# Cross-attention of a decoder's first layer rebuilt around pairs of heads

### Which function is being tuned?

```python
def _L0_xattn_ref(x, latents, mask, g_x, b_x, g_l, b_l, w_q, w_kv, w_out, g_o, b_o):
    H, DH = (8, 64)
    scale = DH ** (-0.5)
    xn = _ln(x, g_x, b_x)
    ln = _ln(latents, g_l, b_l)
    q = ln @ w_q
    kv_in = jnp.concatenate([xn, ln], axis=1)
    k, v = jnp.split(kv_in @ w_kv, 2, axis=-1)
    split = lambda t: t.reshape(t.shape[0], t.shape[1], H, DH).transpose(0, 2, 1, 3)
    q, k, v = (split(q) * scale, split(k), split(v))
    sim = jnp.einsum('bhid,bhjd->bhij', q, k)
    m = jnp.concatenate([mask, jnp.ones((B, Lq), dtype=bool)], axis=1)[:, None, None, :]
    sim = jnp.where(m, sim, -jnp.finfo(sim.dtype).max)
    attn = jax.nn.softmax(sim, axis=-1)
    out = jnp.einsum('bhij,bhjd->bhid', attn, v)
    out = out.transpose(0, 2, 1, 3).reshape(B, Lq, H * DH)
    return _ln(out @ w_out, g_o, b_o)

x = _layernorm(x + _L0_xattn_ref(ctx_1024, x, mask_BxS2_bf1, ...), axis=-1)
```

### Which lines change?

The scores are made once, with queries on the partitions. An item is one pair of heads with one tile of 128 queries; there are eight items for each sequence, 32 in all. The two heads of a pair have their 64 rows of q and k on rows 0 to 63 and 64 to 127 of TensorE (`tile_position`). The mask is added by a bfloat16 product into the same bank. VectorE takes the maxima of two heads at once, ScalarE the exponentials with their sums, TensorE turns the twelve 128x128 blocks of weights, ScalarE copies them to SBUF, and the products with v stand on two column tiles. The reciprocals of the sums are spread out by GpSimd, turned by TensorE, and multiplied in by VectorE. The stages of three items overlap (scores of n, turning of n-1, values of n-2), and the projections of the next sequence are spread over the items by the table `INPUTS`, through one bank. Loops over sequences are unrolled, and the semaphores of the items are shared with the feed-forward stage of the second layer, which has steps of the same kinds. The two constants for the spare rows go.

The added lines, cut (what they replace stands in the kernel above):

```diff
+def lasting(chip, name, names):
+    of = chip.lasting.get(name)
+    chip.lasting[name] = Steps(of.sem, names, of.begun + of.turn) if of else Steps(chip.stay.enter_context(chip.nc.semaphore(name)), names)
+    return chip.lasting[name]
...
+    KT, PAIRS = NK // P, H // 2
+    ITEMS, N = PAIRS * QT, B * PAIRS * QT
...
+        qT, kT, v = sb("qT", [P, 2, PAIRS, S]), sb("kT", [P, 2, PAIRS, NK]), sb("v", [P, 2, KT, H * DH])
+        p, pT = sb("p", [P, 2, 2, NK]), sb("pT", [P, 2, 2 * KT, P])
+        top, den, inv = sb("top", [P, 2, 2]), sb("den", [P, 2, 2]), sb("inv", [P, 2, 2])
+        spread, attT = sb("spread", [P, 2, 2, DH]), sb("attT", [P, 2, PAIRS, S])
+        mask_u8, mask, first_row = sb("mask_u8", [1, B, S2], U8), sb("mask", [P, B, S2], BF16), sb("first_row", [P, P], BF16)
...
+        INPUTS = [["z0", "z1"], ["q0", "q1"], ["y", "k0"], ["k1", "l0"], ["k2", "k3"], ["l1", "v0"], ["v1", "v2"], ["v3", "v4", "v5"]]
+        A0 = ["z0", "z1"] + KINDS + VALUES
+        BANK = lambda name, b: A0.index(name) % 8 if b == 0 else 7
+        SET = lambda n: 3 * (n % 2)
+        flat = lambda n: ps[:, SET(n):SET(n) + 3, :].rearrange("p a k -> p (a k)")
...
+            def spread_out(n):
+                eng.wait_ge(*inv_s.done(f"inv{n}"))
+                if n >= 2:
+                    eng.wait_ge(*pe_v.done(f"V{n - 2}"))
+                nc.gpsimd.tensor_copy(spread[:, n % 2, :, :], inv[:, n % 2, :].unsqueeze(2).to_broadcast([P, 2, DH])).then_inc(*spread_s.end(f"R{n}"))
...
+            def maxima(n):
+                eng.wait_ge(*pe_s.done(f"S{n}"))
+                nc.vector.tensor_reduce(top[:, n % 2, :], flat(n).rearrange("p (j k) -> p j k", j=2), AX.X, ALU.max, negate=True).then_inc(*top_s.end(f"top{n}"))
+            def inverses(n):
+                eng.wait_ge(*exp_s.done(f"X{n}"))
+                if n >= 2:
+                    eng.wait_ge(*spread_s.done(f"R{n - 2}"))
+                nc.vector.reciprocal(inv[:, n % 2, :], den[:, n % 2, :]).then_inc(*inv_s.end(f"inv{n}"))
+            def attended(n):
+                b, i = n // ITEMS, n % ITEMS
+                eng.wait_ge(*pe_v.done(f"V{n}"))
+                dst = attT[:, b % 2, i // QT, i % QT * P:(i % QT + 1) * P]
+                nc.vector.tensor_copy(dst, ps[:, 6, P:2 * P]).then_inc(*att_s.end(f"inv{n}"))
+                eng.wait_ge(*att_s.done(f"inv{n}"))
+                nc.vector.tensor_tensor(dst, ps[:, 6, 0:P], dst, ALU.mult).then_inc(*att_s.end(f"att{n}"))
...
+            for n in range(N + 2):
+                b, i = n // ITEMS, n % ITEMS
+                if n < N:
+                    maxima(n)
+                names = [k for k in (INPUTS[i] if b < B else []) if k[0] != "v" and (b + 1 < B or k == "y")]
+                for at, name in enumerate(names[:2] + [None] * (2 - len(names))):
+                    if name == "y":
+                        if b:
+                            out_copied(b - 1)
+                    elif name:
+                        kept(name, b + 1)
+                    if at == 0:
+                        if 1 <= n <= N:
+                            inverses(n - 1)
+                        if n >= 2:
+                            attended(n - 2)
+                if b + 2 < B:
+                    if i == 4:
+                        opened(b + 2)
+                    if i == 5:
+                        variances(b + 2)
+                    if i == 7:
+                        normed(b + 2)
+                if 1 <= b < B:
+                    for at, part in ((3, out_stats), (4, out_normed), (5, sum_stats), (6, sum_normed)):
+                        if i == at:
+                            part(b - 1)
...
+            def values(name, b):
+                eng.wait_ge(*pe_a.done(f"{name}_{b}"))
+                nc.scalar.activation(v[:, b % 2, int(name[1]), :], ps[:, BANK(name, b), :], ACT.Copy).then_inc(*val_s.end(f"{name}_{b}"))
+            def weights(n):
+                eng.wait_ge(*top_s.done(f"top{n}"))
+                if n >= 2:
+                    eng.wait_ge(*pe_t.done(f"T{n - 2}"))
+                for j in range(2):
+                    last = nc.scalar.activation(p[:, n % 2, j, :], flat(n)[:, j * NK:(j + 1) * NK], ACT.Exp, bias=top[:, n % 2, j:j + 1],
+                                                accum_out=den[:, n % 2, j:j + 1])
+                last.then_inc(*exp_s.end(f"X{n}"))
+            def turned(n):
+                eng.wait_ge(*pe_t.done(f"T{n}"))
+                if n >= 2:
+                    eng.wait_ge(*pe_v.done(f"V{n - 2}"))
+                for j in range(2):
+                    last = nc.scalar.activation(pT[:, n % 2, j * KT:(j + 1) * KT, :].rearrange("p i q -> p (i q)"), flat(n)[:, j * NK:(j + 1) * NK], ACT.Copy)
+                last.then_inc(*copy_s.end(f"c{n}"))
+            for name in VALUES:
+                values(name, 0)
+            for n in range(N + 1):
+                b, i = n // ITEMS, n % ITEMS
+                names = [k for k in (INPUTS[i] if b + 1 < B else []) if k[0] == "v"]
+                early = names[:1] if len(names) > 1 else []
+                for name in early:
+                    values(name, b + 1)
+                if n:
+                    turned(n - 1)
+                if n < N:
+                    weights(n)
+                for name in names[len(early):]:
+                    values(name, b + 1)
...
+            def inputs(name, b):
+                bank = ps[:, BANK(name, b), :]
+                at = A0.index(name)
+                if b == 0:
+                    if at >= 8:
+                        eng.wait_ge(*kept_s.done(f"{A0[at - 8].replace('z', 'kv')}_0"))
+                elif name == "z0":
+                    if b > 1:
+                        eng.wait_ge(*val_s.done(f"v{KT - 1}_{b - 1}"))
+                elif name == "k0" and b >= 2:
+                    eng.wait_ge(*close_s.done(f"y_{b - 2}"))
+                elif at > A0.index("v0"):
+                    eng.wait_ge(*val_s.done(f"{A0[at - 1]}_{b}"))
+                else:
+                    eng.wait_ge(*kept_s.done(f"{A0[at - 1].replace('z', 'kv')}_{b}"))
+                if name == "z0":
+                    eng.wait_ge(*open_s.done(f"zn_{b}"))
+                if name == "q0":
+                    eng.wait_ge(*kept_s.done(f"kv1_{b}"))
+                if name[0] == "z":
+                    tiles = range(CT) if name == "z0" else range(CT, KT)
+                    for i, kt in enumerate(tiles):
+                        last = nc.tensor.transpose(bank[:, i * P:(i + 1) * P], z[:, kt, :], chip.ident[:, :])
+                elif name[0] in "ql":
+                    g, wt = int(name[1]), wq if name[0] == "q" else wkv
+                    for i, c in enumerate((2 * g, 2 * g + 1)):
+                        last = nc.tensor.matmul(bank[:, i * S:(i + 1) * S], wt[:, c * P:(c + 1) * P], kvT[:, S2:NK], start=True, stop=True)
+                elif name[0] == "k":
+                    c = int(name[1])
+                    last = nc.tensor.matmul(bank, wkv[:, c * P:(c + 1) * P], kvT[:, 0:S2], start=True, stop=True)
+                else:
+                    i = int(name[1])
+                    last = nc.tensor.matmul(bank, kvT[:, i * P:(i + 1) * P], wkv[:, H * DH:2 * H * DH], start=True, stop=True)
+                last.then_inc(*pe_a.end(f"{name}_{b}"))
+            def scores(n):
+                b, c, q = n // ITEMS, n % ITEMS // QT, n % QT
+                if n % ITEMS == 0:
+                    eng.wait_ge(*kept_s.done(f"l1_{b}"))
+                if n == 0:
+                    eng.wait_ge(*val_s.done(f"v{KT - 1}_0"))
+                    eng.wait_ge(rows_set, 1)
+                if n >= 2:
+                    eng.wait_ge(*copy_s.done(f"c{n - 2}"))
+                at, half = SET(n), b % 2
+                for bank in (at, at + 2):
+                    nc.tensor.matmul(ps[:, bank, :], first_row[:, :], mask[:, b, :], start=True, stop=False)
+                def product(j, dst, lo, hi):
+                    rows = slice(DH * j, DH * j + DH)
+                    return nc.tensor.matmul(dst, qT[rows, half, c, q * P:(q + 1) * P], kT[rows, half, c, lo:hi],
+                                            start=(hi == NK), stop=True, tile_position=(DH * j, 0))
+                product(0, ps[:, at, :], 0, S2)
+                product(1, ps[:, at + 1, S:2 * S], S2, NK).then_inc(*pe_l.end(f"L{n}"))
+                product(1, ps[:, at + 2, :], 0, S2)
+                eng.wait_ge(*pe_l.done(f"L{n}"))
+                product(0, ps[:, at + 1, 0:S], S2, NK).then_inc(*pe_s.end(f"S{n}"))
+            def turned(n):
+                eng.wait_ge(*exp_s.done(f"X{n}"))
+                flat_p = p[:, n % 2, :, :].rearrange("p j k -> p (j k)")
+                for k in range(2 * KT):
+                    last = nc.tensor.transpose(flat(n)[:, k * P:(k + 1) * P], flat_p[:, k * P:(k + 1) * P], chip.ident[:, :])
+                last.then_inc(*pe_t.end(f"T{n}"))
+            def values(n):
```

(115 more changed lines are left out.)

293 lines of the change are left out of this document (74 added, 219 removed).

### What does the profiler show before the change?

How to read it: one execution, slowest core, us unless ns; L and a number is a source line. 1 busy time by engine, 2 the same in 40 slices (tenths; PEclk the granted TensorE clock), 3 DMA queues, 4 the chain that set the end, 5 groups by cost and what they waited for, 6 DMA issues and landing times. The chain is left out here.

```text
span 3071.8 us, 46013 instructions
## 1 busy us (share of the span) xinstructions
PE 2633.9 (86%) x15672; PEld 1550.6 (50%) x15697; DVE 1713.3 (56%) x3808; ACT 1201.6 (39%) x3124; POOL 1018.9 (33%) x860
## 2 busy tenths in 40 slices
PE   5979999856976799999899998999687797798898
PEld 2436766423544455555555555555444544454343
DVE  3445655344633777777777777777454322363333
ACT  1423222112520466666666666666242110154121
POOL 1010000010110777777777777778200000100000
PEclk8989999657966899999999999999887797799799
DMA  2100000000000000000000000000000010100010
GB/s 64 29 5 1 0 0 0 0 2 13 2 1 17 30 8 15 15 23 8 16 15 15 23 8 13 18 15 1 4 12 1 15 40 0 21 2 11 22 41 17
DMA packets 42403, 41.67 MB, mean 14 GB/s; under 512 B 6924, under 2 KB 31283, under 8 KB 42179
## 3 DMA queue, kind: packets, MB, share of 16 engines
q1 hardware_dynamic: 42178, 38.82, 4.8%
HBM read 33.23 MB, written 0.52 MB: 11 GB/s over the span
## 5 line engine op out<-in xcount | busy, mean ns | idle before, releaser
L2789 POOL TENSOR_TENSOR l1fb_p<-l1fb_p,l1fb_rden 128x640 f32<-128x640 f32 x192 | 240.8, 1254 | 261.6 <-DVE l1fb_rden L2856 261.6
L2781 POOL TENSOR_TENSOR l1fb_rinv<-l1fb_ssq,neghalf 128x8 f32<-128x8 f32 x192 | 315.4, 1642 | 8.4 <-DVE l1fb_ssq L2846 8.3
L2985 PE MATMUL ps<-l1fb_wqkv,l1fb_xs 128*128 128x512 f32 x576 | 298.3, 628 | 9.3 <-DVE l1fb_xs L2812 4.3
L2941 ACT ACTIVATE l1fb_p<-ps,l1fb_shift 128x128 f32<-128x128 f32 (+1 forms) x768 | 282.7, 393 | 0.3
L2851 DVE TENSOR_REDUCE l1fb_shift<-ps 128x4 f32<-128x640 f32 x192 | 157.8, 822 | 108.5 <-PE ps L3015 107.0
L2783 POOL TENSOR_TENSOR l1fb_qk<-l1fb_qk,l1fb_rinv 128x512 f32<-128x512 f32 x192 | 202.5, 1055 | 15.1
L2922 ACT ACTIVATE l1fb_sq<-ps 128x512 f32<-128x512 f32 x192 | 114.9, 598 | 177.1 <-PE ps L2985 164.1
L2941 ACT ACTIVATION_READ_ACCUMULATOR l1fb_p<-ps,l1fb_shift 128x1 f32 x768 | 168.9, 220 | 0.0
L3001 PE MATMUL ps<-ident,l1fb_qk 128*128 128x128 f32 x768 | 125.6, 286 | 39.3 <-DVE l1fb_attT L2865 29.8
L3015 PE MATMUL ps<-l1fb_kT,l1fb_qT 64*128 64x128 f32 (+1 forms) x1536 | 147.6, 311 | 0.0
L2839 DVE TENSOR_TENSOR l1fb_r<-ps,l1fb_turn_tab 128x256 f32<-128x256 f32 x384 | 142.9, 413 | 0.0
(11 more groups left out here) (720 smaller groups left out, 5853.0 us busy)
## 6 DMA issues: line engine op xcount, KB each, us to landing
l1fb_wqkv<-in_L_ffn_Wqkv SPq DMA_DIRECT2D x24, 256.0 KB, 2.7
l3f_w<-in_L_ffn_W SPq DMA_DIRECT2D x21, 256.0 KB, 3.1
l2f_w<-in_L_ffn_W SPq DMA_DIRECT2D x16, 256.0 KB, 3.0
l1fb_wqkv<-in_L_ffn_Wqkv SPq DMA_DIRECT2D x6, 512.0 KB, 4.3
l1fb_wo<-in_L_ffn_Wo SPq DMA_DIRECT2D x6, 512.0 KB, 3.9
l1fb_w<-in_L_ffn_W SPq DMA_DIRECT2D x6, 341.0 KB, 3.0
l3x_k<-l3x_k SPq DMA_DIRECT2D x8, 128.0 KB
l1fb_w<-in_L_ffn_W SPq DMA_DIRECT2D x6, 128.0 KB
```

The costliest lines, as they stand in the source:

```text
L2781: nc.gpsimd.tensor_tensor(w.rinv[:, u, :], w.ssq[:, u, :], chip.neghalf[:, 0:8], ALU.pow).then_inc(*w.unit_norm.end(f"rinv{u}"))
L2789: nc.gpsimd.tensor_tensor(p, p, w.rden[:, c, :, :].rearrange("p j q -> p (j q)").unsqueeze(2).to_broadcast([P, 2 * QT, SEEN]), ALU.mult)\
L2941: last = nc.scalar.activation(w.p[:, c % 4, j, q, 0:hi - lo], ps[:, SCORE_BANK(c) + j, lo:hi], ACT.Exp, bias=w.shift[:, c, j, q:q + 1], ac ...
L2985: nc.tensor.matmul(ps[:, PROJ_BANK(u), :], w.xs[:, x.odd, q * P:(q + 1) * P], w.wqkv[:, col:col + 512], start=True, stop=True)\
```

### What were the times without the change?

| | before |
|---|---|
| time, median of 3 (lowest to highest) | 3077.07 us (3064.59 to 3080.1) |
| the profiled execution: time | 3073.55 us |
| the profiled execution: span | 3071.8 us |
| PE busy | 2633.9 us (86%) |
| DVE busy | 1713.3 us (56%) |
| ACT busy | 1201.6 us (39%) |
| POOL busy | 1018.9 us (33%) |
| mean granted TensorE clock | 0.901 |
| the rewritten stage, first DVE instruction to first of the next stage | 176.2 to 571.2 us |

### What did the forecast say?

TensorE was taken to bound the stage: 24 items at 8.9 us and eight at 7.2 make 271 us, plus 48 not hidden, 319 against 395 before. That is 76 us less, so 3002 us, range 2965 to 3040.

### Faster or slower?

New time over old: 0.9605, so faster.

| | before | after |
|---|---|---|
| time, median | 3077.05 us (3064.59 to 3080.1, 4 runs) | 2948.21 us (2946.56 to 2969.41, 4 runs) |
| span of the profiled execution | 3071.8 us | 2945.1 us |
| rewritten stage: its first DVE instruction to the next stage's first matmul | 176.2 to 571.6, 395.4 us | 178.9 to 443.6, 264.7 us |
| PE busy in the stage | 362.4 us | 239.6 us |
| DVE busy in the stage | 219.9 us | 133.8 us |

The kernel is 129 us faster, a ratio of 0.9605 with a 95% interval of 0.9554 to 0.9656. The whole difference of the spans (126.7 us) lies in the stage, 130.7 us; what stands ahead of it is 2.7 us longer and what stands behind it 1.3.

The account below looks back on a forecast made before the run.

Parts of the forecast that it names:

- TensorE bounds the stage: Rewritten stage: TensorE is busy 90 of the 93.7 us between two sequences, so all 76 us saved are on the path.
- 7.0 us an item of masks, scores, turns and values: TensorE's sum for one item: mask 0.45, scores 1.5, twelve turns 2.6, turned reciprocals 0.2, values 2.2 us.
- the turns, put at 2.6 us: TensorE, each item: twelve turns take 2.6 us, summed at 1.67 ns a float32 column.
- The sum had 319: Whole stage: 271 us of items plus 48 us not hidden make 319 us, against 395 before.
- The values, put at 2.2 us: TensorE, each item: value products take 2.6 us in series, 2.2 with paired tiles overlapping in part.
- The scores, put at 1.5 us: TensorE, each item: 1536 score columns take 2.6 us in series, 1.3 fully together, 1.5 with partial overlap.
- the masks 0.54 and not 0.45: TensorE, each item: the bfloat16 mask product takes about 0.45 us, an estimate.
- The loop of turn, copy, exponential and next turn: Between engines, each item: about 6.7 us, under TensorE's 8.9, so it costs only in the last items.
- Projections and output product: TensorE: about 7,900 and 1,000 columns add 15 us a sequence, 1.9 us an item.
- Outside the items: Stage ends, not hidden: opening norm 11 us, first projections 22, closing norms with the drained pipeline 15.

### Why was the prediction wrong?

I forecast 3002 us, 75 less than before, in a range of 2965 to 3040. It was 2948, 129 less: the right direction for the right reason, with a size that missed the range.

The main cause of the outcome is TensorE's own time. It bounded the stage before and bounds it after: its busy time in the stage fell from 362.4 to 239.6 us, 122.8 us, and the stage shortened by 130.7. Two parts carry this. One is the set of scores that is no longer made: left out of the kernel before, alone, with its maxima, it shortened the stage by 94.3 us, and put back into the changed kernel it lengthened it by 79.6. The other is that two heads run together on TensorE: in series, the changed kernel took 3020.7 us and its stage 72.0 us more, of which about 5 belong to a stretch at half the clock and 67 to the products. Against them stand the turns of the weights, which the old form did not need: by the time line 1.37 us and 0.20 for the reciprocals in each of 32 items, 50 us. The overlap of sequences is the smaller part: with each sequence run alone the stage grew by 21.4 us. These sizes depend on each other and don't simply add up. Along one way they do: 395.4 us before; 352.1 with the new form but heads in series and sequences alone; 286.1 with the heads paired; 264.7 with the projections between the items. Of the first two lengths some 3 and 6.5 us are stretches at half the clock that the last two don't have, so the pairing is rather 60 us of this path than 66.

Step by step:

- TensorE bounds the stage, and all that it is spared comes off the end: right for the 24 items with projections, and within 0.1 us an item for the last eight (below). In an item of the last sequence after the change it is busy 5.46 of 5.49 us, and the kernel outside the stage changed by less than 3 us on either side.
- 7.0 us an item of masks, scores, turns and values: this is the step that failed; it was 5.49. The mis-sized term is above all the turns, put at 2.6 us and measured at 1.37. I took them at the 1.67 ns a column of a float32 product. The trace of before had already shown the right price. Its time line has two groups of eight turned maxima, and a group of eight takes about 1.0 us with its tail, so one turn about 0.11 us, an estimate:

```profile
235.90 1.04 PE L2084 MATMUL ps<-ident,l0x_nm 128*128 128x128 f32 x8
237.91 1.09 PE L2084 MATMUL ps<-ident,l0x_nm 128*128 128x128 f32 x8 [0.98 <-DVE l0x_nm L1967]
```

  Each turn there is one record, each product two. With the turns made as products with the identity, and nothing else changed, the kernel took 2996.4 us, which is nearly the time that I had forecast; the stage grew by 44.2 us, to 308.9. The sum had 319, so part of that nearness is luck.
- The values, put at 2.2 us, took 1.56, 20 us over 32 items. I had read the pair's overlap from a short group in another stage, two products with the start of the next group behind them, where what follows may have set the start and not the pair. Twelve in a row overlap better: 1.56 us against 2.39 in series.
- The scores, put at 1.5 us, took 1.82, and the masks 0.54 and not 0.45, 13 us in all the other way. The 1.5 did not follow from what I read beside it: paired score products of another stage that took 0.77 us in place of 0.96 would have given 2.1 by the same ratio.
- The loop of turn, copy, exponential and next turn, put at 6.7 us: in the trace the exponentials are through 4.8 us after the start of the turns (417.11 to 421.95), and TensorE starts the next turns only after 5.49. It was over-sized by the same turns; that it would not bound the items with projections was right, and it did not bound the last eight either. There another loop, which I had not listed, is level with TensorE: the next masks wait until ScalarE has copied the turned weights out of their banks. Turns 1.37, copies 1.51, masks 0.54 and scores 1.82, with 0.25 for the steps between, are 5.49 us, and TensorE's own work is about 0.1 less. Shorter values alone would win no more than that 0.1 us in such an item, an estimate from these lengths.
- Projections and output product, 1.9 us an item: 7.37 us is the mean of the first 24 items, 1.88 more than the bare 5.49. Right, with a little waiting in it: through the one bank that they share TensorE waited 3.7 us in all for ScalarE's copies of v.
- Outside the items I had 48 us, 33 ahead and 15 behind; it was 24.3 ahead and 17.9 behind, 42.2.

The sum closes: 271 us of items became 222.5, and 48 became 42.2, so the stage took 264.7 us and not 319.

Of the Trainium skill two places bear on this. "TensorE: Matmul & The Clock Gate", section "Terms", says that on trn2 the transpose mode is four times as fast for float32. This case agrees that it is faster, but measures twice: 1.37 us for twelve turns against 2.79 for the same blocks by products. "TensorEngine Tiling (Array Packing)", section "Theoretical Speedup", gives up to twice the speed for a dimension of at most 64; here pairs took 1.82 us in place of 3.10 for the scores, a factor of 1.7 with a wait of up to 0.33 us in the serial ones, and 1.56 in place of 2.39 for the values, a factor of 1.5.

### What carries over to other kernels?

Price each kind of instruction by its own rows: a float32 turn and a float32 product of the same 128 columns differ by two on TensorE, and the number of records a line has for each instruction tells which is which. Where TensorE is busy throughout, a softmax that makes its scores twice to save a turn of the weights is worth a second look: here the first set of scores, with its maxima and their turns, cost 94 us and the turns of the weights 50. And heads of 64 rows should stand so that neighbours on TensorE are of different tiles; this was worth some 60 us of stage, and all the overlap between sequences 21.

### What did the runs show of the hardware?

- Turning a 128x128 float32 block by TensorE's transpose took 0.114 us in a row of twelve, at full granted clock; by a product with the identity 0.232 us.
- Two products of 64 output columns on different column tiles, or of 64 rows on different row tiles, ran together at 1.5 times (values, 1.56 against 2.39 us) and 1.7 times (scores, 1.82 against 3.10 us, a wait in the serial ones included) the speed of the same products in series, and this at float32 and at the granted clock of 1.00, which is 2.4 GHz.
- In the changed kernel TensorE had stood idle for 9.6 us ahead of the stage's first matmul, and in the 24.3 us of opening and first projections the mean granted clock was 0.71; in the items it was 1.00.
- The clock has a small part in the gain, though the stage's mean is 0.96 before and after. In the last sequence of the kernel before, TensorE fell to half its clock (0.50, which is 1.2 GHz), and the 16 records of q's projection took 6.35 us; in the third sequence, at 1.00, they took 3.50. From the turns of the tokens to the end of these records it is 9.07 us against 5.73, so 3.3 of the 130.7 us are this stretch, which the changed kernel's items don't have. In both sequences TensorE had waited 0.97 us just before, so why the clock fell in one of them stays open.

```profile
378.26 3.67 PE L2050 MATMUL ps<-l0x_kvT,w_L_xattn_w_q 128*64 128x256 f32 x16
...
470.77 6.51 PE L2050 MATMUL ps<-l0x_kvT,w_L_xattn_w_q 128*64 128x256 f32 x16
...
470.80:476.50 5.70, 5.70 (x15) 3.14 (x15) 0.63 (x1) 5.29 (x1) 0.00 (x0) 0.50 0.00 0
```
